# Windowed cross-attention: adding the weighted values on GpSimd before the transposes, in six of sixteen steps

## What was changed

In the steps named by `ADDED`, GpSimd adds the second neighbour's weighted values onto the first's, for each of the two tiles, right after the weighting. TensorE then transposes the sum and the third neighbour alone, 8 transposes for 12. The low half of the tokens' columns for steps 8, 12 and 14 is made by VectorE and not by GpSimd; ScalarE makes the high half for these earlier in its list, and the squares of one tile later. The contexts' squares get one more addition on GpSimd, and TensorE sums them with half of the matmuls.

```diff
+ADDED = (1, 3, 5, 7, 9, 11)
+LOW_ON_DVE = (8, 12, 14)
 GpSimd:
+                def add_squares():
+                    pool.wait_ge(cT_squared, 3)
+                    nc.gpsimd.tensor_tensor(later_sq[:, :, 0, :], later_sq[:, :, 0, :], later_sq[:, :, 1, :],
+                                            ALU.add).then_inc(cT_squared, 1)
+                def add_two(g):
+                    pool.wait_ge(pair_wv, g + 1)
+                    for s in range(2):
+                        at = s * WIN * D
+                        nc.gpsimd.tensor_tensor(wv[:, g % 2, at:at + D], wv[:, g % 2, at:at + D],
+                                                wv[:, g % 2, at + D:at + 2 * D], ALU.add).then_inc(tile_added, 1)
                 columns_low(1)
+                add_squares()
                 split_wo()
                 for g in range(NP):
-                    if g + 2 < NP:
+                    if g + 2 < NP and g + 2 not in LOW_ON_DVE:
                         columns_low(g + 2)
...
                         weigh(g - 1)
+                        if g - 1 in ADDED:
+                            add_two(g - 1)
 ScalarE:
                 for g in range(3, NP):
                     copy_out(g - 3)
-                    if g + 2 < NP:
+                    if g + 2 in LOW_ON_DVE:
+                        square_tokens(g - 1, 1)
+                    elif g + 2 < NP:
                         columns_high(g + 2)
...
-                    square_tokens(g, 1)
+                    if g + 3 in LOW_ON_DVE:
+                        columns_high(g + 3)
+                    else:
+                        square_tokens(g, 1)
 VectorE:
+                def columns_low(g):
+                    dve.wait_ge(cols_high, g + 1)
+                    dve.wait_ge(cols_split, g)
+                    nc.vector.tensor_tensor(xT_hl[:, g % 2, 1].rearrange("p s k t -> p (s k t)"),
+                                            xT[:, g % 2].rearrange("p s k t -> p (s k t)"),
+                                            xT_hl[:, g % 2, 0].rearrange("p s k t -> p (s k t)").bitcast(F32),
+                                            ALU.subtract).then_inc(cols_split, 1)
...
                     reduce(g)
+                    if g + 3 in LOW_ON_DVE:
+                        columns_low(g + 3)
 TensorE:
                 def sum_group_squares():
-                    pe.wait_ge(cT_squared, 3)
+                    pe.wait_ge(cT_squared, 4)
                     for n in range(AHEAD, EDGE + 1):
-                        for k in range(KC):
-                            cols = edge_sq[:, k, :] if n == EDGE else two_sq[:, n - AHEAD, k, :]
-                            last = nc.tensor.matmul(o_ps[:, n:n + 1], cols, ones[:, 0:1], start=(k == 0), stop=(k == KC - 1))
+                        last = nc.tensor.matmul(o_ps[:, n:n + 1], later_sq[:, n - AHEAD, 0, :], ones[:, 0:1], start=True, stop=True)
...
-                        for j in range(WIN):
+                        for j in terms:
...
                     for s in range(2):
-                        last = transpose_tile(a_ps[:, s * D:(s + 1) * D], g % 2, s)
+                        if g in ADDED:
+                            pe.wait_ge(tile_added, 2 * ADDED.index(g) + s + 1)
+                        last = transpose_tile(a_ps[:, s * D:(s + 1) * D], g % 2, s, (0, WIN - 1) if g in ADDED else range(WIN))
```

More of the change, by code:

```diff
@@ L204, in window_attention @@
         two_sq = sq_mem[:, SQ_ONE:SQ_ONE + SQ_TWO].rearrange("p (n k r) -> p n k r", k=KC, r=P)
+        later_sq = sq_mem[:, SQ_ONE:SQ_ONE + SQ_TWO + SQ_EDGE].rearrange("p (n k r) -> p n k r", k=KC, r=P)
         edge_sq = sq_mem[:, SQ_ONE + SQ_TWO:SQ_ONE + SQ_TWO + SQ_EDGE].rearrange("p (k r) -> p k r", k=KC)
@@ L332, in window_attention @@
         pair_wv = sem("pair_wv")
+        tile_added = sem("tile_added")
         pair_aT = sem("pair_aT")
@@ L584, in square_contexts @@
                                             ALU.mult).then_inc(cT_squared, 1)
+                def add_squares():
+                    pool.wait_ge(cT_squared, 3)
+                    nc.gpsimd.tensor_tensor(later_sq[:, :, 0, :], later_sq[:, :, 0, :], later_sq[:, :, 1, :],
+                                            ALU.add).then_inc(cT_squared, 1)
                 def columns_low(g):
                     pool.wait_ge(cols_high, g + 1)
+                    if g - 1 in LOW_ON_DVE:
+                        pool.wait_ge(cols_split, g)
                     nc.gpsimd.tensor_tensor(xT_hl[:, g % 2, 1].rearrange("p s k t -> p (s k t)"),
@@ L1576, in values, with transpose_tile @@
                     gather(t // TPB, t % TPB, v_win, D, tile_v)
-                def transpose_tile(to, slot, s):
+                def transpose_tile(to, slot, s, terms=range(WIN)):
                     at = s * WIN * D
                     for k in range(KC):
-                        for j in range(WIN):
+                        for j in terms:
                             last = nc.tensor.matmul(to[:, k * P:(k + 1) * P],
```

## The program it belongs to

```python
B, S, D, H, K = 8, 512, 256, 16, 512      # f32; hd = D // H = 16
q = split(rmsnorm(x, gamma_q) @ Wq.T)     # (B, H, S, hd)
kn = rmsnorm(ctx, gamma_kv)
k, v = split(kn @ Wk.T), split(kn @ Wv.T)
mask = abs(arange(K)[None, None, :] - idx[:, :, None]) <= 1      # three contexts for a token
w = where(mask, square(relu(q @ k^T / sqrt(hd))), 0)
out = (w / maximum(w.sum(-1), 1e-6)) @ v
return x + out @ Wo.T
```

## The kernel as it stood

| | |
|---|---|
| time, median of 3 runs | 125.04 us (123.42 to 126.04) |
| the profiled execution: its own time, its span | 123.25 us, 121.5 us |
| TensorE matmuls, busy | 115.1 us (95%) |
| VectorE busy | 99.9 us (82%) |
| ScalarE busy | 95.9 us (79%) |
| GpSimd busy | 87.1 us (72%) |
| chain that ended last | PE 83%, DVE 7%, POOL 2% |
| mean granted clock of TensorE | 0.994 |

### Profiler output for the unedited kernel

One profiled execution on the slowest core, in us unless ns is written; L12 is line 12 of the kernel. 1 busy time (PEld: TensorE's weight loads), 2 busy tenths in 40 slices (PEclk: granted clock), 3 DMA queues, 4 the chain that ended last, 5 costly groups with the idle time before them and its releaser, 6 DMA issues.

```text
span 121.5 us, 2719 instructions
## 1 busy us (share of the span) xinstructions
PE 115.1 (95%) x882; PEld 108.7 (89%) x882; DVE 99.9 (82%) x185; ACT 95.9 (79%) x237; POOL 87.1 (72%) x62
## 2 busy tenths in 40 slices
PE   6979999999999999999999999999999999999960
PEld 6868989979999999999999999999999999988840
DVE  2799699989887879979797869797979798897720
ACT  4469789899998979988989789898997989692310
POOL 3004992856659794979898949798989894949910
PEclk9999999999999999999999999999999999999997
DMA  2888334870656798579962665589672202020252
GB/s 62 217 342 267 89 90 119 192 309 7 260 170 179 175 242 286 166 186 216 351 192 89 206 217 162 159 210 329 220 245 80 86 0 86 0 86 5 86 201 77
DMA packets 11237, 20.24 MB, mean 167 GB/s; under 512 B 1600, under 2 KB 2880, under 8 KB 11216
## 3 DMA queue, kind: packets, MB, share of 16 engines
q1 hardware_dynamic: 10896, 19.57, 52.5%
q10 hardware_dynamic: 320, 0.43, 1.2%
HBM read 10.29 MB, written 4.19 MB: 119 GB/s over the span
## 4 chain that ended last, share of the span: by engine, by line
PE 83%; DVE 7%; POOL 2%; DMA 1%; issue 1%; ACT 1%; DVEq 0%; POOLq 0%
PE q_ps L1482 20%; PE o_ps L1482 15%; PE a_ps L1582 14%; PE v_ps L1552 9%; PE k_ps L1552 9%; PE kv_ps L1482 6%; POOL wv L609 2%; PE k_ps L1582 2%; DMA idx_sb<-idx_all 1%; PE kv_ps L1605 1%; PE kv_ps L1526 1%; PE o_ps L1502 1%; PE v_ps L1514 1%; DVE wq_hl L1077 1%; DVE table L1094 1%
## 5 line engine op out<-in xcount | busy, mean ns | idle before, releaser
L598 POOL TENSOR_TENSOR wv<-v_sb,w_sb 128x1536 f32<-128x1536 f32 x14 | 39.5, 2823 | 2.6 <-DVE w_sb L1182 1.7
L1192 DVE TENSOR_TENSOR prod<-k_ps,q_sb 128x768 f32<-128x768 f32 x32 | 30.6, 956 | 8.0 <-PE k_ps L1552 6.5
L588 POOL TENSOR_TENSOR xT_hl<-xT,xT_hl 128x512 fp32r<-128x512 f32 x16 | 20.6, 1290 | 22.1 <-ACT xT_hl L768 19.8
L1482 PE MATMUL q_ps<-wq_hl,xT_hl 128*128 128x256 f32 x192 | 26.1, 284 | 0.2 <-DVE wq_hl L1077 0.2
L1200 DVE TENSOR_REDUCE score<-prod 128x96 f32<-128x1536 f32 x15 | 26.2, 1744 | 0.0
L1482 PEld LDWEIGHTS q_ps<-wq_hl,xT_hl 128*128 128x128 f32 x192 | 24.4, 188 | 1.3 <-DVE wq_hl L1077 0.5
L801 ACT ACTIVATE v_sb<-v_ps 128x768 f32<-128x768 f32 x31 | 25.2, 813 | 0.1
L1582 PE MATMUL a_ps<-ident,wv 128*128 128x128 f32 x174 | 21.4, 273 | 0.0
L1482 PE MATMUL o_ps<-wo_hl,aT_hl 128*128 128x256 f32 x156 | 20.6, 281 | 0.0
L1482 PEld LDWEIGHTS o_ps<-wo_hl,aT_hl 128*128 128x128 f32 x156 | 19.4, 188 | 0.2
L1582 PEld LDWEIGHTS a_ps<-ident,wv 128*128 128x128 f32 x174 | 19.4, 141 | 0.1
(11 more groups left out here) (136 smaller groups left out, 148.7 us busy)
## 6 DMA issues: line engine op xcount, KB each, us to landing
xT<-x_cols SPq DMA_DIRECT2D x16, 256.0 KB, 3.9
x_sb<-x_rows SPq DMA_DIRECT2D x8, 512.0 KB, 5.1
out<-x_sb SPq DMA_DIRECT2D x15, 256.0 KB, 3.3
table<-kv_hi SPq DMA_DIRECT2D x12, 126.0 KB
table<-kv_lo SPq DMA_DIRECT2D x12, 126.0 KB
table<-kv_hi SPq DMA_DIRECT2D x9, 128.0 KB, 2.6
table<-kv_lo SPq DMA_DIRECT2D x9, 128.0 KB, 2.8
cT<-ctx_cols SPq DMA_DIRECT2D x1, 396.0 KB, 7.2
```

What stands on the lines that cost most here:

```text
L588: nc.gpsimd.tensor_tensor(xT_hl[:, g % 2, 1].rearrange("p s k t -> p (s k t)"), xT[:, g % 2].rearrange("p s k t -> p (s k t)"), xT_hl[:, g ...
L598: nc.gpsimd.tensor_tensor(wv[:, g % 2, :].rearrange("p (a d) -> p a d", d=HD), v_sb[:, g % 2, :].rearrange("p (a d) -> p a d", d=HD), w_sb ...
L1192: nc.vector.tensor_tensor(prod[:, s, :].rearrange("p (j d) -> p j d", j=WIN), k_win[:, 0:WIN * D].rearrange("p (j d) -> p j d", j=WIN), q_ ...
L1482: last = nc.tensor.matmul(to, columns[:, x, k, :], weights_hl[:, y, k, :], start=(n == 0 and k == 0), stop=(n == len(PARTS) - 1 and k == K ...
```

## On the chip

Slower: a run takes 2.2% more time than it did.

The changed kernel takes 126.73 us (median of 4 runs, 126.24 to 127.54) beside 124.61 us before: a ratio of 1.0218, 95% interval 1.0164 to 1.0272. It is slower by about 2%. Some executions of a kernel fall into a slower state than the others, and all ratios here are of executions outside it, so a ratio need not be the quotient of the medians beside it. The profiled execution took 127.02 us, with a span of 125.3 us. The profiled execution of before (123.25 us) was some 1.4 us quicker than its median, so differences between the two traces come out larger than the ratio.

What follows compares the result with a forecast made beforehand. TensorE was taken as the bound, with 3.5 us at most to gain and about half given back: 1.2 us from six short steps and 0.4 us from sums of squares, 1.6 to 1.8 us, so 123.3 us, range 121.4 to 125.2.

Steps and rivals of the forecast that it cites:

- VectorE gets a subtraction of 512 columns three times, each about the 0.68 us of the attention's: On VectorE: the change adds three subtractions of 512 columns, each about 0.68 us like the attention's.
- That the next, full step (one with 12 transposes) takes this work up: On VectorE: the three added subtractions, each about 0.68 us, are taken up by the next, full step.
- What is added fits, barely: On GpSimd: two additions at 0.67 us after the weighting end near 64.9, about when the second tile's transposes would start.
- The gain, 0.2 us for each short step and 0.4 us from the sums of squares: Short steps give 1.2 us in six; before the steady steps VectorE, almost always busy, leaves about 0.4 us of 0.84.
- In a short step ScalarE's copy of the values leaves 0.2 us free: The second gather of values, at 60.30, waits for ScalarE's copy ending at 60.11: only 0.19 of 0.44 us is free.
- the rest of the 3.5 us: On TensorE: 3.5 us at the most, 2.6 us from fewer transposes in six steps and 0.84 us from sums of squares.
- The way to a slower kernel: Transposes wait 0.8 us in six steps, GpSimd stays behind, time near 128 us; slower by over 2% had chance 0.06.

## Looking back

### Why the prediction was wrong

The prediction was 123.3 us, slightly faster; the kernel took 126.73 us beside 124.61 us. The direction was wrong.

**The main cause.** The change gives VectorE three subtractions whose two inputs both lie in SBUF, at a point of its list where GpSimd is reading SBUF too, and VectorE's instruction stands still until GpSimd's has ended. Each took 1.41 to 1.80 us. With these three made by an operation of one SBUF input at the same places, they took 0.68 us each and the kernel 1.0042 of the time of before, where the changed kernel takes 1.0218. So about 1.8%, some 2.2 us, is due to the hold-up of these three, about four fifths of the loss; by the two intervals this is good to about 1 us. With the additions left out and the subtractions still on VectorE the kernel stayed slow, at 1.0251 (1.0128 to 1.0374). A subtraction of the same size with one input in PSUM, the attention's, took 0.68 us in the middle of a GpSimd instruction.

The Trainium skill, SBUF — State Buffer, section Who interferes with whom, says that a "DVE instruction with two SBUF inputs contends with a GpSimd instruction that reads SBUF". The trace agrees: in the changed kernel the subtraction that starts at 52.85 us beside GpSimd's residual ending at 54.06 ends at 54.61, and the one that starts at 91.12 beside a weighting ending at 91.98 ends at 92.53, both 0.55 us after GpSimd. The same section says that `tensor_reduce` never contends on trn2; the one-input operation is such a reduction, and it took 0.68 us beside the same residual.

**Step by step.**

- *"VectorE gets a subtraction of 512 columns three times, each about the 0.68 us of the attention's": this is the step that failed.* The attention's subtraction takes one input from PSUM. The moved one takes both from SBUF, and it met a GpSimd instruction each time: 1.76, 1.80 and 1.41 us.
- *That the next, full step (one with 12 transposes) takes this work up:* right for 0.68 us, wrong for what came. With the operation of one input the steps that hold it took 5.70, 5.70 and 5.95 us, against 5.78, 5.80 and 6.01 before. With the held-up subtraction they took 6.75, 6.80 and 6.59 us. VectorE has some 0.5 us of idle time in a step; a hold-up of 1.1 us goes beyond that, and TensorE then waits for the product (0.49 us) and for the weights (0.21 us).
- *"What is added fits, barely", on the two additions a step:* true in only three of the six steps with additions. In the other three the transposes of the second tile waited for its addition, and the 8 took 1.25 us for 0.87. They took 1.23 and 1.21 us in two of these steps also with the one-input operation, so VectorE's hold-up is not what makes the additions late. A side effect was missed as well. The two additions of step 4 put GpSimd's residual onto an older subtraction of two SBUF inputs, the contexts' low half. It took 1.41 us for 0.42, and the step 8.01 us for 7.10. Without the additions the same instruction took 0.42 us again. With all low halves on GpSimd the kernel stood at 1.0102 (1.0047 to 1.0156) with the additions and at 0.9968 (0.9903 to 1.0032) with them left out.
- *The gain, 0.2 us for each short step and 0.4 us from the sums of squares:* too high. With the second neighbour's values left out in six steps (8 transposes, no additions), the low halves on GpSimd and the shorter sums of squares, the kernel took 0.9968 of the time of before (0.9903 to 1.0032). VectorE's first product of step 3, which was to come 0.4 us earlier, came at 33.74 us in the changed kernel and at 33.63 before; in four of the five further kernels with the shorter sums it came between 33.47 and 33.66, and later in the fifth.
- *In a short step ScalarE's copy of the values leaves 0.2 us free:* that the copy stands close behind the shorter steps was right, but the 0.19 us read as free there was not: in the trace of before the weight loads of that gather begin at 60.16 us, 0.05 us after the copy ends, and the gather takes 0.48 us for the usual 0.35. With the copy put ahead, the kernel that leaves the second neighbour's values out took 0.9903 (0.9874 to 0.9931). What the prediction left out is VectorE: in this kernel TensorE may not gather the second keys before VectorE's first product, nor project the queries before its weights. In that last kernel the loads for the keys begin 0.05 to 0.06 us after the product ends, and those for the queries 0.11 to 0.12 us after the weights, in all six short steps. Before the change the queries followed the weights as closely in eight of the twelve steps 3 to 14, so TensorE's list had little room to get shorter there. That VectorE is what held most of the rest of the 3.5 us is read from these traces; no run made VectorE's list shorter.
- *The way to a slower kernel, late weights and additions that hold the transposes by 0.8 us in each of six steps:* the hold of the transposes was 0.4 us in three steps, and it is not what made the kernel slow, since it was there with the one-input operation too, at 1.0042. With all low halves back on GpSimd, more work for it, the kernel was faster than the changed one: 1.0102 beside 1.0218.

What stays open: the one-input kernel still stands at 1.0042, not distinguishable from before. Its step 4 is 0.9 us longer through the contexts' subtraction; that this is what eats the rest of the gain was not tried by itself. The kernel with 8 transposes, no additions and the low halves on GpSimd has no such hold-up and stood 0.9 us lower, at 0.9968, but the two intervals overlap.

### What to carry to other kernels

Before work is moved from GpSimd to VectorE, look where its operands lie: here a subtraction with two inputs in SBUF had to be priced with the GpSimd instruction that ran at that time, and the row with one input in PSUM gave too low a price. Moving the start of a GpSimd instruction did the same to a VectorE instruction that nobody touched. And where every list is nearly full, less work for the busiest engine is worth only the slack of the list that stands next behind it, so read that slack first, for each wait of that engine in a step.

### What the runs showed of the hardware

When a VectorE subtraction of two SBUF inputs meets a GpSimd instruction, it is not slowed in proportion: the 512-column one ended 0.55 us after GpSimd's instruction in all three steps of the changed kernel, whether that had just begun (at 52.76 us) or was near its end (at 91.98 us), and 0.54 to 0.55 us after it in the three of the kernel that kept them on VectorE and left the additions out. A subtraction of that size with one input in PSUM took 0.68 us while GpSimd ran. The waiting instruction also goes ahead of GpSimd's next: the residual that started at 91.94 us took 1.74 us for 1.30. In the profile such a hold-up shows as busy time, not as a wait: VectorE's busy time rose by 4.9 us, and no row of the waits names GpSimd as what VectorE waited for.
